# A graph layer on one core: two groups of edges load later, and the source numbers come in two loads

**Profiler page.** How to read it: one execution, slowest core, us unless ns; L and a number is a source line. 1 busy time by engine, 2 the same in 40 slices (tenths; PEclk the granted TensorE clock), 3 DMA queues, 4 the chain that set the end, 5 groups by cost and what they waited for, 6 DMA issues and landing times.

```text
span 490.9 us, 18841 instructions
## 1 busy us (share of the span) xinstructions
PE 456.6 (93%) x5765; PEld 411.4 (84%) x5765; DVE 389.3 (79%) x1267; ACT 308.8 (63%) x831; POOL 356.2 (73%) x381
## 2 busy tenths in 40 slices
PE   4987899999999999999999999999999999999660
PEld 4886799899999889989989988999898998899540
DVE  5885767798888888888888888888888888888465
ACT  5558766666656666666665666666656666666530
POOL 5767777777777777777777777777777777777732
PEclk9999999999999999999999999999999999999975
DMA  6994444444454445535455444554545454454310
GB/s 229 303 283 132 119 139 133 119 143 140 129 145 126 137 131 139 144 114 146 135 133 144 131 131 129 141 147 113 150 128 140 138 137 125 129 156 128 105 29 16
DMA packets 61097, 67.94 MB, mean 138 GB/s; under 512 B 13846, under 2 KB 41069, under 8 KB 61069
## 3 DMA queue, kind: packets, MB, share of 16 engines
q1 hardware_dynamic: 44397, 40.11, 27.1%
q0 software_dynamic: 11840, 24.27, 19.3%
q10 hardware_dynamic: 4832, 3.23, 2.3%
HBM read 62.66 MB, written 4.89 MB: 138 GB/s over the span
## 4 chain that ended last, share of the span: by engine, by line
PE 87%; DVE 4%; issue 3%; ACT 2%; DMA 2%; POOL 1%; DVEq 0%; SPq 0%; POOLq 0%; ACTq 0%
PE pre L927 38%; PE pre L909 21%; PE pagg L958 12%; PE pagg L967 4%; PE pnx L881 3%; PE pagg L961 3%; PE pre L849 2%; PE pna L899 2%; DMA xT_all<-in_xT 1%; POOL gath L550 1%; ACT parts L711 1%; PE pnx L888 1%; DMA gath<-psrc_d,idx 1%; DVE xT_all L1429 0%; ACT lhs L665 0%
## 5 line engine op out<-in xcount | busy, mean ns | idle before, releaser
L550 POOL DMA_INDIRECT gath<-psrc_d,idx x354 | 336.7, 951 | 109.3 <-issue 104.8
L927 PE MATMUL pre<-parts,pick 128*128 128x128 bf16 x3450 | 207.6, 219 | 0.0
L927 PEld LDWEIGHTS pre<-parts,pick 128*128 128x128 bf16 x3450 | 201.3, 99 | 3.2
L702 ACT ACTIVATE h<-pre 128x512 f32<-128x512 f32 x104 | 61.7, 593 | 98.3 <-DVE pre L1302 73.8
L909 PE MATMUL pre<-win,lhs 128*128 128x128 f32 x800 | 115.5, 287 | 2.7 <-issue 2.7
L909 PEld LDWEIGHTS pre<-win,lhs 128*128 128x128 f32 x800 | 96.8, 191 | 7.1 <-issue 3.0
L1311 DVE TENSOR_TENSOR pick<-pna,node_ids 128x640 bf16<-128x640 uint16 x230 | 99.7, 483 | 3.5 <-ACT pna L694 0.9
L665 ACT ACTIVATE lhs<-dstb,base_col 64x512 f32<-64x512 int32 x104 | 73.4, 706 | 8.9 <-DMA lhs<-in_efT 8.2
L1302 DVE TENSOR_TENSOR pre<-pre,gath 128x512 f32<-128x512 f32 x100 | 63.3, 633 | 15.8 <-issue 7.9
L958 PE MATMUL pagg<-h,onehot 128*64 128x128 f32 x832 | 68.9, 286 | 6.6 <-issue 5.4
L668 ACT ACTIVATE lhs<-lhs 64x512 f32<-64x512 f32 x104 | 65.2, 627 | 3.3
(11 more groups left out here) (153 smaller groups left out, 386.3 us busy)
## 6 DMA issues: line engine op xcount, KB each, us to landing
dstb<-in_dst_flat SPq DMA_DIRECT2D x100, 128.0 KB
lhs<-in_efT SPq DMA_DIRECT2D x100, 128.0 KB
gath<-psrc_d,idx POOLq DMA_INDIRECT x354
win<-pdst_d SPq DMA_DIRECT2D x100, 32.0 KB
xT_blk<-in_xT SPq DMA_DIRECT2D x25, 64.0 KB
x_all<-in_x SPq DMA_DIRECT2D x25, 64.0 KB
xT_all<-in_xT SPq DMA_DIRECT2D x6, 256.0 KB, 7.3
srcb<-src_d SPq DMA_DIRECT2D x23, 64.0 KB
```

The source lines that it names most:

```text
L550: nc.gpsimd.indirect_dma_start(out=gath[:, j, c, :], out_offset=None, in_=psrc_d, in_offset=bass.IndirectOffsetOnAxis(ap=idx[:, j, c:c + 1 ...
L702: nc.scalar.activation(h[:, j, :, :], pre[j][:, :].rearrange("p (c f) -> p c f", f=D), ACT.Silu).then_inc(h_ready, 1)
L927: mm = nc.tensor.matmul(pre[j][:, PC * D:(PC + 1) * D], lhsT=pick[PICKED.index(j)][:, b, :], rhs=parts[:, k, b, :], start=False, stop=(b = ...
```

**Timings so far.**

| what | before |
|---|---|
| median of 3 executions | 493.4 us (491.21 to 493.63) |
| profiled execution | 492.73 us, of which the trace's span is 490.9 us |
| granted TensorE clock, mean | 0.981 |
| TensorE busy with matmuls | 456.6 us (93%) |
| GpSimd busy | 356.2 us (73%) |
| VectorE busy | 389.3 us (79%) |
| ScalarE busy | 308.8 us (63%) |
| idle of GpSimd before the 354 gathers from psrc_d | 109.3 us, of which 104.8 us is its own issue |
| first gather of x | starts at 3.82 us, after 2.68 us of waiting for src_i |
| chain that ended last | PE 87%, DVE 4%, issue 3%, ACT 2%, DMA 2%, POOL 1% |

**Computes.**

```python
# 3125 nodes of 128 features; 53125 edges sorted by dst, of 64 features
msg_in = jnp.concatenate([x[src], x[dst], edge_attr_64], axis=-1)
messages = jax.nn.silu(msg_in @ W1 + b1) @ W2 + b2
aggregated = jax.ops.segment_sum(messages, dst, num_segments=3125)
aggregated = aggregated / jnp.clip(count, 1.0)[:, None]
gate_in = jnp.concatenate([x, aggregated], axis=-1)
gate, transform = jax.nn.sigmoid(gate_in @ Wg + bg), jnp.tanh(gate_in @ Wt + bt)
updated = gate * x + (1.0 - gate) * transform
out = _layernorm(x + (_layernorm(updated) * gamma + beta))
```

**Patch.** The load of the source numbers, 416 columns, is split: the first 16 columns, those of iteration 0, have a load and a semaphore of their own, on which GpSimd waits ahead of its first gather, and the rest follows. ScalarE issues the edge loads of groups 0 and 1 of iteration 0 where it issued all four; those of groups 2 and 3 it issues once the source table has been copied to SBUF. The transposed windows of groups 2 and 3 move behind the bf16 copy of the table, ahead of the weight loads and the first Silus.

```diff
@@ -37,6 +37,7 @@
 FEW = 2
 EDGES_AT = 3
 SOON = 2
+SOONER = 2
 TURN_AT = 9
 XW_AT = 12
 PIECES = 3
@@ -245,6 +246,7 @@
         PREP_IDENT = 5
         base_in = sem("base_in")
         xw_in = sem("xw_in")
+        src_first = sem("src_first")
         xw_mm = sem("xw_mm")
         xw_ready = sem("xw_ready")
         bad_ready = sem("bad_ready")
@@ -525,7 +527,7 @@
             nc.gpsimd.iota(iota_i[:, :], pattern=[[1, P]], base=0, channel_multiplier=0).then_inc(iota_ready, 1)
             nc.gpsimd.iota(node_i[:, :], pattern=[[0, 1]], base=WIN, channel_multiplier=-1).then_inc(iota_ready, 1)
 
-            pool.wait_ge(src_in, 16)
+            pool.wait_ge(src_first, 16)
             for j in range(NG):
                 for c in range(GT):
                     nc.gpsimd.indirect_dma_start(
@@ -589,7 +591,8 @@
 
         @block.scalar
         def _(act):
-            act.dma_start(src_i[:, :], src_pt).then_inc(src_in, 16)
+            act.dma_start(src_i[:, 0:TILES], src_pt[:, 0:TILES]).then_inc(src_first, 16)
+            act.dma_start(src_i[:, TILES:], src_pt[:, TILES:]).then_inc(src_in, 16)
             act.dma_start(base_i[:, :], base_tab.to_broadcast([P, NBASE])).then_inc(base_in, 16)
             act.dma_start(dst_i[:, :], dst_pt).then_inc(tab_in, 16)
             act.dma_start(open_i[:, :], open_tab.to_broadcast([P, NBASE])).then_inc(tab_in, 16)
@@ -609,7 +612,7 @@
                                  .to_broadcast([P, NB, P]), ACT.Identity, bias=node_p[:, 0:1],
                                  scale=float(P)).then_inc(ids_ready, 1)
             act.wait_ge(xT_in[EDGES_AT], 16)
-            for j in range(NG):
+            for j in range(SOONER):
                 load_edges(act, 0, j)
 
             def load_weights():
@@ -765,13 +768,18 @@
                         place_bias()
 
             act.wait_ge(prep, BASE_COL)
-            for j in range(NG):
+            for j in range(SOONER):
                 onehot_T(0, j)
+            act.wait_ge(psrc_sb, NCH)
+            for j in range(SOONER, NG):
+                load_edges(act, 0, j)
             act.wait_ge(flag_ready, 1)
             bad_v = act.value_load(flag[0:1, 0:1], min_val=0, max_val=3 * P)
             with act.If(bad_v == 0):
                 act.wait_ge(psrc_sb, NCH)
                 nc.scalar.activation(parts[:, 0, :, :], pst[:, 0, :, :], ACT.Copy).then_inc(part_ready[0], 1)
+                for j in range(SOONER, NG):
+                    onehot_T(0, j)
                 load_weights()
                 first_silus()
                 run_iterations(act, body, {2: keep_fold})
@@ -1061,6 +1069,7 @@
             nc.vector.tensor_scalar(node_p[:, :], node_f[:, :], -1.0, float(WIN + AWAY), ALU.mult, ALU.add).then_inc(prep, 1)
             nc.vector.tensor_scalar(ident[:, :], iota_f[:, :], node_f[:, 0:1], float(WIN), ALU.add,
                                     ALU.is_equal).then_inc(prep, 1)
+            dve.wait_ge(src_first, 16)
             dve.wait_ge(src_in, 16)
             for q in range(NQ):
                 nc.vector.tensor_copy(src_f[:, q, :], src_i[:, :].rearrange("p (i t) -> p i t", t=TILES)
```

**Outcome.** Run time stayed within half a per cent, up by 0.36%.

The changed kernel takes 494.26 us (median of 14; 492.69 to 495.58), the kernel before, in the same comparison, 492.50 us (median of 14). The ratio is 1.0036, with a 95% interval of 1.0022 to 1.0049: 1.8 us slower, where 0.9 us were forecast as a gain. The profiled execution took 494.17 us, its span is 492.3 us (490.9 before), its mean granted clock 0.975 (0.981).

A forecast was written before the change was run, and what follows sets the result against it. The prediction took GpSimd's row of gathers to set the end: 1.5 us of earlier start, cut to 1.86 - 1.0, or about 0.9 us, by iteration 2's buffer and ScalarE's slip. It forecast 492.6 us, 490.4 to 495.0.

The forecast's parts named there:

- GpSimd's pace sets the end.: From the first table gather at 25.95 us, GpSimd never pauses beyond its own issue: one gather every 1.25 us.
- The row of table gathers starts 1.5 us sooner.: GpSimd's first table gather: fewer edge loads ahead of the table's stores and a shorter first wait give 1.5 us, at most 2.5.
- Only 1.86 us are to be had in iteration 2.: Iteration 2's first gather, at 46.39 us, needs the buffer that iteration 1's first sum leaves at 44.53 us.
- ScalarE's split slips by up to 1 us.: Late windows and weight loads end at about 31 us, two Silus follow; the split of 32.77 us slips up to 1 us.
- And with it that sum: Iteration 1's first sum slips with ScalarE's split, by up to 1 us, leaving 1.86 - 1.0, about 0.9 us, of the gain.
- the forecast's 0.9 us: The whole kernel's gain left at iteration 2's first gather: 1.86 - 1.0, or about 0.9 us.
- The way to a slower kernel.: Edges land after 27 us, weight loads queue 5 us, split slips 3.5 us, GpSimd waits at 46 us: 1.6 us lost, 495.0 us.

**Why the prediction was wrong.**

The main cause of the 1.8 us is on TensorE: a wait that the change made longer, and the lower clock after it. The two late windows and the six weight loads now stand one behind the other on ScalarE, which releases TensorE's first shifted sums (products of sums that ScalarE copies for it) at 37.91 us, while TensorE is ready at 34.29 us. It stands 3.62 us (1.18 us before the change; this wait is the hole), and its granted clock then is 0.50, the 1.2 GHz level, until 44 us. Iteration 1's first sum starts 1.88 us later than before, and GpSimd, which needs the buffer of that sum, waits 2.77 us. With the hole filled by 14 products that nobody reads, the release came as late (37.87 us), the clock stayed at 1.00, and that sum started at 44.19 us instead of 45.72 us: 1.53 us of its delay are the clock.

The executions bear this out. Of the 26 timed executions of the changed kernel 17 had a mean granted clock of 0.974 or 0.975 and took 493.80 to 495.58 us (median 494.29); the other nine, at 0.978 to 0.984, took 491.61 to 493.47 us (median 492.69), about what the kernel before takes (medians of 492.50 to 492.91 us). Of 80 executions of the kernel before 19 had a mean clock of 0.975 or less, of 34 with the hole filled none. The mean does not say where in the span the clock fell. So where the mean clock stays high the change neither costs nor gains much.

By medians less is shown. With nine products put ahead, so that TensorE comes early (34.5 to 34.8 us in three profiles), the change cost 1.96 us (493.73 us against 491.77 us), and with the hole filled 0.98 us of that came back (492.75 us), half of the loss; the intervals of the two ratios, 1.0011 to 1.0041 and 0.9990 to 1.0014, overlap by a little. The rest, 0.98 us, fits ScalarE's longer row (its split of the table started at 33.24 us with the hole filled, at 31.00 us in the profile without the change) but has not been tried alone.

The Trainium skill, in "TensorE: Matmul & The Clock Gate", Part 1: The HAM clock gate, says that "the default state is throttled, and activity releases the throttle". The trace agrees around the hole: 1.00 before it, 0.50 after it, and 1.00 again from 46 us on, after work without a pause.

Step by step:

- *GpSimd's pace sets the end.* Right: from iteration 2's first gather to the start of the last one the row took 422.2 to 422.9 us in all eleven profiles, so what delays it there is not made up.
- *The row of table gathers starts 1.5 us sooner.* Right in size in these two profiles (24.46 us against 25.95 us, 1.49 us), but partly by luck, and not from both sources. Over all profiles the first table gather came at 25.05, 25.43 and 25.95 us with the edges as before, and with the edges moved at 24.46 to 24.85 us in six and at 25.69 and 25.81 us in two. The small first load of the source numbers gave nothing: the first gather began 0.68 us sooner and took 2.29 us instead of 1.62 us, so the second began at 5.74 us as before. With the edges moved and the source numbers in one load the table's gathers started at 24.48 us, with the split alone at 25.43 us.
- *Only 1.86 us are to be had in iteration 2.* Too much: the gather was put at the end of the sum, but it starts 0.77 us after it (sum ends 46.41 us, gather at 47.18 us; 0.77 or 0.78 us in all seven profiles in which that gather waited for the sum). 1.86 - 0.77 = 1.09 us were there.
- *ScalarE's split slips by up to 1 us.* Right against that profile: 0.39 us (33.16 us against 32.77 us). The weight loads' issue ended at 31.41 us, where about 31 us were put. But in that profile TensorE was late and ScalarE itself stood 1.06 us ahead of its split, for VectorE. With only the source numbers' load split, TensorE was as early as after the change (ready at 34.58 us), and ScalarE's split began at 31.01 us: against that, its longer row costs 2.15 us, and TensorE's wait there was 1.19 us.
- *"And with it that sum".* This is the step that failed. Iteration 1's first sum was taken to slip as ScalarE does; the forecast has no term for TensorE, neither for a longer wait nor for its clock. The sum slipped 1.88 us: 0.39 us of ScalarE and 1.49 us of products at half clock. 1.09 - 1.88 = -0.79 us, the loss that GpSimd shows. Where the clock held (the changed kernel's second profile) the sum slipped 0.22 us and the gather came 0.87 us sooner, 1.09 - 0.22: there the forecast's 0.9 us came out by luck, from a room that was 0.77 us too large and a slip that was 0.8 us too large.
- *The way to a slower kernel.* It had ScalarE slip 3.5 us. The loss came with a slip of 0.39 us, because TensorE was through with its own work 2.05 us sooner and had a hole even so.

Another 0.65 us of the profiled span lie in the last stretch, where seven products whose results nobody reads took 2.67 us instead of 1.99 us at the lower clock. That stretch varies between executions (2.69 us in one where the clock had held earlier, 2.95 us in one without the change), so how much of it belongs to the change is left open.

Three things stay open. The changed kernel was 1.0036 (1.0022 to 1.0049) times the kernel before in one comparison and 1.0015 (0.9996 to 1.0033) in another, where filling the hole made no difference to the median; 13 of 14 executions had the low mean clock in the first and 4 of 12 in the second, and why so many in the first is not known. With the clock kept, the gain of 0.9 us does not show in any median: the kernels with the hole filled took 492.75 to 493.10 us, and single executions of them up to 494.96 us. And the loss with the split alone, 1.0010 (0.9990 to 1.0029), is not told from none.

**What to carry to other kernels.**

When a change brings one engine forward and another back, look at the wait between them: on TensorE a wait can have a second price, the lower clock of what comes after it, and here a hole that grew from 1.18 us to 3.62 us cost more than the slip of ScalarE beside it (1.49 us against 0.39 us). The slack of a buffer ends not with the instruction that frees it, but where the next user was seen to start after it (0.77 us here). And where medians of the same program differ by as much as the effect, sort the executions by their granted clock, or make the disputed stretch the same in every execution, before comparing.

**What the runs showed of the hardware that was not expected.**

- GpSimd's second gather starts at 5.74 us with the first one begun at 3.14 us or at 3.82 us; the first ends at 5.43 or 5.44 us in both. What it waits for in there the profile does not show.
- TensorE's first block of x landed sooner with the split load: it started between 4.64 and 5.43 us in the six profiles with the split and no products ahead, at 5.84 and 7.00 us in the two without. The Trainium skill, in "DMA: Bandwidth & Descriptors", Queues, rings and completion order, says that each DMA engine goes round the queues that have work, packet by packet; a large load on ScalarE's queue would then share the engines with the first block on the other queue. The landing times (3.8 us after, 5.7 us before) agree with that, but no run isolates it.
- An earlier start is no earlier finish: begun at 5.02 us, TensorE's first 16 products lasted until 13.3 us in one execution of the changed kernel, and until 11.3 us, begun at 5.13 us, in another. Records of this one kind last from 553 ns down to 274 ns in the first stretch, while the granted clock is shown as 1.00 from 5 us on: at the start of the program that column did not show the pace. It matters later: in the eight profiles with no products ahead TensorE was ready for the shifted sums 23.0 to 23.8 us after these 16 products had ended (11.3 to 13.3 us), while ScalarE released them at 37.7 to 38.1 us in the four with the edges moved and nothing in the hole.
